# A recurrence with attention-like tiles and experts on one core: the expert planner re-paced, with periodic wide slots

### Which function is being tuned?

```python
def cell(h, x):                                   # GRU, 256 steps, 4 sequences, width 256
    gi, gh = x @ W_ih + b_ih, h @ W_hh + b_hh
    i_r, i_z, i_n = jnp.split(gi, 3, axis=-1); h_r, h_z, h_n = jnp.split(gh, 3, axis=-1)
    r, z = jax.nn.sigmoid(i_r + h_r), jax.nn.sigmoid(i_z + h_z)
    return (1.0 - z) * jnp.tanh(i_n + r * h_n) + z * h
h = scan(cell, cond, x)
y = bitlinear(h, w_gate, norm_gate)               # RMS norm, 8 bit activations, ternary weights
gate, up = jnp.split(y, 2, axis=-1)               # 704 each
x = x + bitlinear(gate * jax.nn.sigmoid(gate) * up, w_down, norm_down)
c = causal_depthwise_conv(x, cond, K=4)           # taps along time
scores = softmax(c @ gate_w.T)                    # 16 experts, top 6, renormalised
out = sum_e combine[:, e] * swiglu(c, w13[e], w2[e]) + swiglu(c, sw13, sw2)
x = x + out
```

### What does the change do?

Each expert product of 12 matmuls is dealt out one matmul at a time, not three, and every dependent piece stands at least one slot behind what it needs, the vector work included. An ordinary slot earns 1,680 columns and every sixteenth up to 6,144, ahead of which the "o" pieces are held back for three slots; behind slot 255 a slot still earns 2,048. A slot with under 1,536 columns is filled with matmuls that write unused columns of `bZ` or `bR`. The burst of 14 matmuls of 512 columns moves from the end of slot 87 to slot 88, behind the logits, and the first experts to slot 89. The last tile has its own, longer row of places (`LAST`), so its block's logits stand at slot 290 instead of 280. The weight preparation is dealt over slots by another rule.

```diff
 WIDE = Tile(1, 2, 3, 5, 6, 7, (8, 11, 14), 1, 1, 2, 3, 4, 18, 21, 22, 23, 24, 25, (26, 27, 28, 29), 30)
-TILE_AT = [CLOSE if n % 2 else WIDE for n in range(TILES)]
+LAST = Tile(2, 2, 3, 7, 7, 8, (9, 12, 15), 0, 0, 1, 1, 2, 17, 22, 22, 24, 26, 28, (29, 30, 31, 32), 33)
+TILE_AT = [LAST if n == TILES - 1 else CLOSE if n % 2 else WIDE for n in range(TILES)]
...
-BLOCK_AT = [STEPS * (2 * B + 2) + 24 for B in range(BLOCKS)]
+BLOCK_AT = [STEPS * (2 * B + 2) + TILE_AT[2 * B + 1].halo + 1 for B in range(BLOCKS)]
...
-PACE, BURST, FILL = 2048, 14, 512
+PACE, FAT, FAT_EVERY, TAIL_PACE, STREAM = 1680, 6144, 16, 2048, 1536
+BURST, FILL = 14, 512
...
 def expert_plan():
-    pe, at = {}, {name: {} for name in ("sig", "t", "t2", "a", "split", "result")}
-    gu = [Piece("gu", c, part) for c in range(CHUNKS) for part in range(4)]
+    never = 10 ** 6
+    pe, at = {}, {name: {} for name in ("u", "o", "c", "sig", "t", "t2", "a", "split", "result")}
+    done = lambda name, c, t: c < 0 or at[name].get(c, never) < t
+    gu = [Piece("gu", c, part) for c in range(CHUNKS) for part in range(12)]
     outs = [Piece("o", c, part) for c in range(CHUNKS) for part in range(3)]
     pairs = [NF * B + NSH + 2 * p for B in range(BLOCKS) for p in range(NR // 2)]
-    load, u_at = {}, {}
-    def vector(name, c, first):
-        t = max([first, *at[name].values()])
-        while load.get(t, 0) > 1 or load.get(t, 0) + attn_vector(t) > 2:
-            t += 1
-        load[t] = load.get(t, 0) + 1
-        at[name][c] = t
-        return t
-    t, credit = BLOCK_AT[0], 0
+    queue = {name: [c for c in range(CHUNKS) if name != "a" or c % NF >= NSH] for name in ("sig", "t", "t2", "a", "split")}
+    is_fat = lambda t: FAT_EVERY and t < T and (t - BLOCK_AT[0]) % FAT_EVERY == FAT_EVERY // 2
+    t, credit = BLOCK_AT[0] + 1, 0
     while outs:
-        credit += PACE - attn_columns(t)
         todo = pe.setdefault(t, [])
-        if pairs and pairs[0] + 1 in u_at and t >= u_at[pairs[0]] + 2 and t >= BLOCK_AT[pairs[0] // NF] + R_CT + 1:
+        credit += (FAT if is_fat(t) else PACE if t < T else TAIL_PACE) - attn_columns(t)
+        if pairs and done("u", pairs[0], t - 1) and t > BLOCK_AT[pairs[0] // NF] + R_CT:
             c = pairs[0]
-            if c % NF == NSH or at["a"].get(c - 1, t) < t:
-                pairs.pop(0)
-                todo.append(Piece("c", c, 0))
+            if c % NF == NSH or done("a", c - 1, t):
+                todo.append(Piece("c", pairs.pop(0), 0))
+                at["c"][c] = at["c"][c + 1] = t
                 credit -= 512
-                for d in range(2):
-                    at["split"][c + d] = vector("a", c + d, max(t, at["t2"][c + d])) + 1
         while True:
             o, g = outs[0] if outs else None, gu[0] if gu else None
-            if o and not t >= at["split"].get(o.chunk, t) + (2 if o.part == 2 else 1):
+            if o and not done("split", o.chunk, t - (o.part == 2)):
                 o = None
-            if o and o.chunk % NF == 0 and o.part == 0 and o.chunk and not t > at["result"][o.chunk // NF - 1]:
+            if o and o.chunk % NF == 0 and o.part == 0 and not done("result", o.chunk // NF - 1, t):
                 o = None
-            if g and not (t >= BLOCK_AT[g.chunk // NF] and (g.chunk < 2 or t > at["t2"].get(g.chunk - 2, t))):
+            if g and not (t > BLOCK_AT[g.chunk // NF] and done("t2", g.chunk - 2, t)):
                 g = None
-            pick = o if o and (not g or 4 * (3 * o.chunk + o.part) < 3 * (4 * (g.chunk - LAG) + g.part)) else g or o
-            if not pick or credit < (256 if pick.kind == "o" else 384):
+            if o and g and any(is_fat(t + k) for k in (1, 2, 3)):
+                o = None
+            pick = o if o and (not g or is_fat(t) or 12 * (3 * o.chunk + o.part) < 3 * (12 * (g.chunk - LAG) + g.part)) else g or o
+            if not pick or credit < (256 if pick.kind == "o" else 128):
                 break
-            credit -= 512 if pick.kind == "o" else 768
+            credit -= 512 if pick.kind == "o" else 256
             (outs if pick.kind == "o" else gu).pop(0)
             todo.append(pick)
-            c = pick.chunk
-            if pick.kind == "gu" and pick.part == 3:
-                u_at[c], at["sig"][c] = t, t + 1
-                vector("t2", c, vector("t", c, t + 1))
-                if c % NF < NSH:
-                    at["split"][c] = at["t2"][c] + 1
-            if pick.kind == "o" and pick.part == 2 and c % NF == NF - 1:
-                at["result"][c // NF] = t
+            if pick.kind == "gu" and pick.part == 11:
+                at["u"][pick.chunk] = t
+            if pick.kind == "o" and pick.part == 2:
+                at["o"][pick.chunk] = t
+                if pick.chunk % NF == NF - 1:
+                    at["result"][pick.chunk // NF] = t
         credit = min(credit, 512)
+        columns = attn_columns(t) + sum(256 if p.kind == "gu" else 512 for p in todo)
+        if t < T and columns < STREAM:
+            todo.append(Piece("fill", t, -(-(STREAM - columns) // 256)))
+        for _ in range(2):
+            c = queue["split"][0] if queue["split"] else None
+            if c is not None and done("t2" if c % NF < NSH else "a", c, t) and done("o", c - 2, t):
+                at["split"][queue["split"].pop(0)] = t
+        c = queue["sig"][0] if queue["sig"] else None
+        if c is not None and done("u", c, t) and done("split", c - 3, t):
+            at["sig"][queue["sig"].pop(0)] = t
+        room = (4 if is_fat(t) else 2 if t < T else 3) - min(1, attn_vector(t))
+        while room > 0:
+            ready = [(c, name) for name, after in (("a", "t2"), ("t2", "t"), ("t", "sig")) for c in queue[name][:1]
+                     if done(after, c, t + 1) and (name != "a" or done("c", c, t + 1))]
+            if not ready:
+                break
+            c, name = ready[0]
+            at[name][c] = t
+            queue[name].pop(0)
+            room -= 1
         t += 1
     return pe, {name: {t: [c for c in slots if slots[c] == t] for t in set(slots.values())} for name, slots in at.items()}
 PREP = NF + (NF + 1) // 2
 PREP_EARLY = 10
-PREP_AT = [*range(9, 29, 2), *[q for q in range(STEPS + 7, 3 * STEPS) if 5 <= q % STEPS < 19 or 22 <= q % STEPS < 26]][:PREP]
+PREP_AT = [*range(9, 29, 2), *[q for q in range(STEPS + 7, 3 * STEPS) if q % 3 != 1 and not STEPS + 26 <= q < STEPS + 30]][:PREP]
 GROUP = 2 * P
 GROUPS = T * NB // GROUP
 GI_AT = 3
...
                 if kind == "gu":
-                    g, xb = part // 2, B % 2
+                    (g, i), xb = divmod(part, 6), B % 2
...
-                    terms = [(wt, xp, k) for wt, xp in ((w13_hi, xc_hi), (w13_lo, xc_hi), (w13_hi, xc_lo)) for k in range(NC)]
-                    for i in range(3 * (part % 2), 3 * (part % 2) + 3):
-                        wt, xp, k = terms[i]
-                        mm = e.matmul(bM[c % 2][:, 256 * g:256 * g + 256], wt[:, f, g, k, :], xp[:, xb, k, :],
-                                      start=(i == 0), stop=(i == 5))
-                    if part % 2:
+                    wt, xp = ((w13_hi, xc_hi), (w13_lo, xc_hi), (w13_hi, xc_lo))[i // NC]
+                    mm = e.matmul(bM[c % 2][:, 256 * g:256 * g + 256], wt[:, f, g, i % NC, :], xp[:, xb, i % NC, :],
+                                  start=(i == 0), stop=(i == 5))
+                    if i == 5:
                         mm.then_inc(S["m_u" if g else "m_g"], 1)
...
+                if kind == "fill":
+                    bank, read = (bZ, "z_done") if c % 8 == 0 else (bR, "r_done")
+                    e.wait_ge(S[read], c + 1)
+                    for _ in range(part):
+                        e.matmul(bank[:, 256:512], identb[:, :], whh_hi[:, 0, 0:256], start=False, stop=False, skip_group_check=True)
...
                 for B, q in blocks_at(t):
                     router(q, B)
+                if t == BLOCK_AT[0]:
+                    burst()
                 for piece in PE_AT.get(t, ()):
                     experts(piece)
                 for n, s in tiles_at(t):
                     attn(s, n)
-                if t == BLOCK_AT[0] - 1:
-                    burst()
```

More of the change, by code:

```diff
@@ L292, in tiles_at @@
         def tiles_at(t):
-            return [(n, t - STEPS * (n + 1)) for n in range(TILES) if 0 <= t - STEPS * (n + 1) < STEPS]
+            return [(n, t - STEPS * (n + 1)) for n in range(TILES) if 0 <= t - STEPS * (n + 1) <= TILE_AT[n].halo]
         def blocks_at(t):
@@ L536, in experts @@
                             e.wait_ge(S["prep_lo"], PREP)
-                    if j == 0 and part == 1:
+                    if j == 0 and part == 4:
                         e.wait_ge(S["xlo_pool"], B + 1)
```

### What did one profiled run look like?

One profiled execution on the slowest core, in us unless ns is written; L12 is line 12 of the kernel. 1 busy time (PEld: TensorE's weight loads), 2 busy tenths in 40 slices (PEclk: granted clock), 3 DMA queues, 4 the chain that ended last, 5 costly groups with the idle time before them and its releaser, 6 DMA issues.

```text
span 777.1 us, 25484 instructions
## 1 busy us (share of the span) xinstructions
PE 720.6 (93%) x10539; PEld 649.8 (84%) x10540; DVE 403.3 (52%) x1705; ACT 262.0 (34%) x1177; POOL 258.6 (33%) x458
## 2 busy tenths in 40 slices
PE   7999857657999999999999999999999999879997
PEld 5889655545998989998999989998999998768996
DVE  4676565663554444554444544454454454446443
ACT  4454554542223322333223322242222323223332
POOL 0242476564121333234121214232322124343232
PEclk9555555556555555555555555555555555789999
DMA  8142342120000000000000000000000000000000
GB/s 302 52 138 97 106 122 84 57 62 29 3 2 2 29 3 2 2 3 30 2 16 2 2 29 3 2 2 29 2 23 2 3 2 3 1 1 15 1 1 14
DMA packets 12644, 24.80 MB, mean 32 GB/s; under 512 B 1984, under 2 KB 5184, under 8 KB 12400
## 3 DMA queue, kind: packets, MB, share of 16 engines
q1 hardware_dynamic: 12096, 22.38, 9.1%
q10 hardware_dynamic: 432, 0.79, 0.3%
HBM read 19.37 MB, written 3.80 MB: 30 GB/s over the span
## 4 chain that ended last, share of the span: by engine, by line
PE 85%; DVE 5%; ACT 3%; POOL 2%; issue 2%; DMA 1%; SPq 0%; ACTq 0%; DVEq 0%; POOLq 0%
PE bM L544 30%; PE bO L565 16%; PE bR L433 11%; PE bZ L433 10%; PE bN L449 4%; PE bN L433 3%; PE bC L554 2%; DVE h L820 2%; PE bM L419 2%; PE bA L490 2%; PE bA L503 1%; ACT h_mul L630 1%; PE bO L419 1%; ACT steps L633 1%; DVE h L823 1%
## 5 line engine op out<-in xcount | busy, mean ns | idle before, releaser
L433 PE MATMUL bR<-h,whh_hi 128*128 128x4 f16 x2048 | 157.7, 172 | 38.8 <-DVE h L820 32.2
L433 PEld LDWEIGHTS bR<-h,whh_hi 128*128 128x128 f16 x2048 | 124.0, 107 | 68.3 <-DVE h L820 45.1
L800 DVE TENSOR_TENSOR_SCAN n_sum<-n_mul,bN 128x24 f32<-128x24 f32 x256 | 51.8, 202 | 202.4 <-ACT n_mul L628 201.2
L544 PE MATMUL bM<-xc_hi,w_lo 128*128 128x256 f32 x400 | 152.2, 391 | 1.5 <-POOL xc_lo L1096 1.5
L628 ACT ACTIVATE n_mul<-bR 128x8 f32<-128x8 f32 x256 | 46.1, 180 | 293.4 <-PE bR L433 292.2
L1115 POOL TENSOR_TENSOR act_lo<-act,act_hi 128x256 fp32r<-128x256 f32 x100 | 73.6, 750 | 166.1 <-ACT act_hi L695 166.0
L544 PE MATMUL bM<-xc_hi,w_hi 128*128 128x256 f32 x400 | 117.3, 387 | 3.5 <-DVE act L980 3.4
L433 PE MATMUL bZ<-h,whh_hi 128*128 128x4 f16 x2048 | 117.6, 166 | 0.0
L544 PEld LDWEIGHTS bM<-xc_hi,w_lo 128*128 128x128 f32 x400 | 108.3, 276 | 5.2 <-issue 3.1
L544 PE MATMUL bM<-xc_lo,w_hi 128*128 128x256 f32 x400 | 110.1, 369 | 0.0
L433 PEld LDWEIGHTS bZ<-h,whh_hi 128*128 128x128 f16 x2048 | 101.6, 103 | 0.0
(11 more groups left out here) (200 smaller groups left out, 1352.3 us busy)
## 6 DMA issues: line engine op xcount, KB each, us to landing
stage<-in_w SPq DMA_DIRECT2D x37, 256.0 KB, 2.7
gi_scratch<-gis SPq DMA_DIRECT2D x7, 384.0 KB, 3.6
gi<-gi_scratch SPq DMA_DIRECT2D x7, 384.0 KB, 3.2
wgf<-in_wgT SPq DMA_DIRECT2D x1, 1408.0 KB, 10.5
xt<-in_xtok SPq DMA_DIRECT2D x8, 128.0 KB, 3.9
out<-x SPq DMA_DIRECT2D x8, 128.0 KB, 1.8
whf<-in_w_hh ACTq DMA_DIRECT2D x1, 768.0 KB, 4.7
wf<-in_w_ih SPq DMA_DIRECT2D x2, 384.0 KB, 6.8
```

Source lines behind the costliest of these rows:

```text
L433: mm = e.matmul(out_of(c), wt[:, k, g * D + c * P:g * D + (c + 1) * P], h16[:, part, 12 * k + 2:12 * k + 12:3], start=False, stop=False, s ...
L544: mm = e.matmul(bM[c % 2][:, 256 * g:256 * g + 256], wt[:, f, g, k, :], xp[:, xb, k, :], start=(i == 0), stop=(i == 5))
L800: e.tensor_tensor_scan(flat(n_sum[:, :, :]), flat(n_mul[:, :, :]), N[:, slot].rearrange("p c b e -> p (c b e)"), 0.0, ALU.mult, ALU.add).t ...
```

### How fast was the old version?

| | |
|---|---|
| median of three runs | 779.3 us (779.05 to 779.63) |
| profiled execution | 778.95 us |
| its span | 777.1 us |
| mean granted TensorE clock | 0.578 |
| TensorE busy | 720.6 us, 93% |
| VectorE busy | 403.3 us, 52% |
| ScalarE busy | 262.0 us, 34% |
| GpSimd busy | 258.6 us, 33% |
| chain of work that ended last | PE 85%, DVE 5%, ACT 3%, POOL 2% |

### What did the forecast say?

TensorE was taken as full at half clock from slot 88 to 256; at 2.05 us, 168 slots are 344 us, ten fat ones add 2.2 each: 367 for 475, 108 less; tail 7 more, giving 678 us, range 638 to 758.

### Faster or slower?

Run time went down by 5.3%.

The changed kernel takes 736.9 us (median of four, 732.1 to 746.7) for 779.2 us before: ratio 0.947, 95% interval 0.935 to 0.958. Measured a second time it took 739.9 us (median of six, 732.0 to 745.9) for 777.5 us, ratio 0.953, interval 0.946 to 0.961. So it is about 40 us faster where 101 us were forecast. The profiled execution took 732.1 us, its span is 730.3 us.

A forecast was written before the change was run, and what follows sets the result against it.

The forecast's parts named there:

- the clock then mostly holds: Slots 88 to 256: full clock, once raised, mostly lasts, so a slot takes 2.05 us and the stretch 367 for 475 us.
- the logits and the wait behind the old burst: After the old burst: clock lost some 7 us after its rise, behind the logits and a 0.84 us wait for xc_lo.
- Every fat slot should restore the clock: Every sixteenth slot: 6,144 columns are over 5 us of dense work at half clock, longer than the burst needed.
- the prices: Ordinary slot: 0.9 us of recurrence matmuls plus 6.6 256-column ones at 0.125 us (full clock), 0.25 (half); 2.05 us taken.
- the tail: After the recurrence slots: average pace falls from 2,048 to 1,959 columns, moving 15,000 columns there, 7 us more.
- if the clock falls again a few us after each fat slot, the time is about 745: Slots 88 to 256: alternative case with only short holds after wide slots, about 745 us; no chance of its own given.

### Why was the prediction wrong by more than half of the gain?

**The main cause.** The kernel became 40 us faster because TensorE runs part of the recurrence at full clock and ordinary slots hold fewer columns; 101 us were forecast because full clock was taken for nearly all slots. Of 156 ordinary slots behind the burst, 38 ran wholly at full clock (1.92 us), 112 at half (2.53 us). In the other six the clock changed. Had those 112 and the six mixed ones also cost 1.92 us, about 70 us more would be gone, to some 660 us, which is past the forecast of 678 us. What the span of the profiled execution gained (46.8 us) is 112 x 0.33 = 37 us from ordinary slots with fewer columns at half clock, 38 x 0.94 = 36 us from those at full clock, some 5 us from the rest, less 20 us for the ten wide slots and 10 us for a longer tail. Split by cause, each of the 150 ordinary slots saved 0.33 us by its fewer columns, 50 us in all, of which wide slots and tail took 30 back, and the 38 at full clock saved 0.61 us more each, 23 us. Two runs without wide slots and at the same average pace agree: with no stretch at full clock before slot 255 the new planner took 760.7 us, and with the burst, which held the clock for 61 us, 741.8 us.

**The step that failed: "the clock then mostly holds".** The prediction took it that full clock, once raised, would last through nearly all of the 168 slots; it lasted for 99 of the 420 us behind the burst. It was argued from the logits and the wait behind the old burst, the only fall between slots 87 and 255 that the old trace showed. With those gone the clock held for 24 us after the burst instead of 7, and then fell four slots behind a tile's start. Even the argument for the old fall is weak: with only the last tile's places changed, and burst, logits and wait where they were, the old kernel held the clock for 27 us in another trace and fell at the same slot, 100. Two things change how long it holds, both shown by runs. One is the number of columns: with a floor of 2,304 columns under every slot, and nothing else changed, the time at full clock rose from 99 to 218 us in the profiles, and the mean clock of every execution (0.670 to 0.738) lay above those of the changed kernel (0.630 to 0.657). Between 1,680 and 2,048 columns no such clear difference was measured. The other is the place of the wide slots: with these five slots later in the tile, and no other edit, the kernel took 706 us instead of 737 to 740 us, at a mean clock of 0.673 to 0.740. The first is dear: with 2,304 columns a slot took 3.06 us at half and 2.07 to 2.16 us at full clock, and a run that reached a mean clock of 0.79 between the burst and slot 255, against 0.62, took 738 us. The second costs nothing. Why the place matters, and so what ends each stretch, stays open.

**What stands behind a wide slot**, read from the traces and not tried by itself. GpSimd makes act_lo, the low part of an expert's activation, and ScalarE must have it before it may write the next activation. Timeline of the changed kernel in slot 130, two slots behind the wide slot 128, which is also a tile's first:

```profile
292.35 0.31 POOL L1059 TENSOR_SCALAR sm<-sm 128x1 f32<-128x1 f32 x1 [2.17 <-DVE sm L890]
...
292.89 0.57 POOL L1062 TENSOR_TENSOR sm<-sm,pw 128x1 f32<-128x1 f32 x1
...
294.09 0.27 POOL L1067 TENSOR_SCALAR sm<-sm 128x1 f32<-128x1 f32 x1
294.31 1.42 POOL L1138 TENSOR_TENSOR act_lo<-act,act_hi 128x256 fp32r<-128x256 f32 x2
295.07 0.38 ACT L723 ACTIVATE act<-bM 128x256 f32<-128x256 f32 x1 [2.07 <-POOL act_lo L1138]
295.09 0.80 PE L588 MATMUL bO<-w_hi,act_lo 128*128 128x256 f32 x2 [0.60 <-POOL act_lo L1138]
295.48 0.42 DVE L1000 TENSOR_TENSOR act<-bM,act 128x256 f32<-128x256 f32 x1 [1.91 <-ACT act L723]
...
296.51 0.22 ACT L656 ACTIVATE steps<-n_sum 128x16 f32<-128x16 f32 x1 [0.92 <-DVE n_sum L823]
```

GpSimd works through the tile's chain of one-column operations for 2.0 us, then through two act_lo, which the wide slot had bunched. ScalarE waits 2.07 us for the first of them, with the recurrence's own operations behind that in its program, and VectorE waits 1.91 us for ScalarE, so the next step of the recurrence comes late: the slot lasts 3.76 us with 1,536 columns. The clock falls within it, at 294.7 us, 6.8 us after it rose and 0.2 us after TensorE itself began a wait of 0.60 us.

In the run with the wide slots at places 5 and 21 of a tile, filled to 8,192 columns (716 us), the stretch after the burst ends at slot 120 instead. Just ahead of it, in slot 119 of its timeline:

```profile
251.67 0.70 ACT L683 ACTIVATE q2T<-bA 128x640 bf16<-128x640 bf16 x1 [0.94 <-PE bA L518]
252.27 0.26 ACT L684 ACTIVATE q2T<-bA 64x128 bf16<-64x128 bf16 x1
252.43 0.37 ACT L725 ACTIVATE act<-bM 128x256 f32<-128x256 f32 x1
252.69 0.18 ACT L653 ACTIVATE n_mul<-bR 128x8 f32<-128x8 f32 x1
252.75 0.18 ACT L655 ACTIVATE h_mul<-bZ 128x8 f32<-128x8 f32 x1
252.83 0.42 DVE L1002 TENSOR_TENSOR act<-bM,act 128x256 f32<-128x256 f32 x1 [1.56 <-ACT act L725]
```

ScalarE's copies of the transposes and a sigmoid, in a row, stand ahead of the recurrence's own n_mul; the slot lasts 3.38 us, and the one behind it has no expert columns. That these waits end the stretch is inferred from where the falls stand in the profiles, not isolated, and not every fall has such a wait: in the 4 us ahead of the first fall of the changed kernel, at 212.8 us, TensorE is never shown idle for more than 0.1 us.

**"Every fat slot should restore the clock"** was wrong in part. The plan could not fill them: they got 3,584 to 6,144 columns, 4,992 on average, since the plan lets only two chunks be in flight in bM and act_hi. Of eight that began at half clock five raised it. Filled up to 8,192 columns all nine did, and the kernel still took 758 us with them at the old places, so this was not what cost the forecast its gain.

**Right: the prices.** An ordinary slot at full clock was put at 2.05 us and took 1.92 to 2.00; at half clock the prediction's own terms give 0.9 + 6.6 x 0.25 = 2.55 us, and it took 2.53. The recurrence's matmuls do start at the same rate at either clock (35 starts in 1 us at 1.00, 34 to 36 at 0.50). The Trainium skill, in the page "TensorE: Matmul & The Clock Gate", section "Wait — 56ns, not 53.3ns?", gives a floor of about 25 ns from start to start however small a matmul is; the trace agrees, with 26 to 29 ns from start to start among the recurrence's matmuls.

**Under-sized: the tail.** It was put at 7 us longer, for 15,000 columns, and is 10.4 us longer. The wide slots' shortfall brought the real work down to 1,874 columns a slot, from 2,046, so 172 x 168 = 29,000 columns moved behind slot 255, at 20 us / 161 / 256 = 0.49 ns each 14 us. That it grew by less is not explained in full; of the old tail 11.0 us ran at half clock, of the new one 7.8. The last tile's new places are not in it: alone in the old kernel they left the tail at 110.2 us.

**What the sum left out or weighed too low.** The weight preparation, dealt over other slots, came with 4 us less up to slot 87 (0.7 us of it stands before slot 0). No run isolates it, but up to slot 87 it is all that differs in the program, and slots 0 to 86 took 162.8 us in both profiles of the change and 165.5 to 166.6 us in three of the old planner. And the case "if the clock falls again a few us after each fat slot, the time is about 745" was in the prediction with no row against it: that is roughly what happened, and it is why the range of 638 to 758 us holds the measured 737 us, which the sum does not reach. This case deserved the larger chance, since the old trace showed one hold only between slots 87 and 255, of 7 us, and none that lasted through a tile.

**The part of each piece**, by medians of runs with pieces taken out: new planner and pace without burst and wide slots 760.7 us (18 us less than 779.2, of which some 4 us are the burst itself, and 8 us less than the mean of those executions of the old kernel that took 763 to 771 us); with the burst behind the logits 741.8 us (19 us less again); with wide slots at 1,680 columns 737 to 740 us (2 to 5 us, not clear of the spread); with the wide slots five slots later 706 us (31 to 34 us less again).

### What carries over to other kernels?

Count a gain from a faster clock only for the stretch that a trace shows it held, and ask where in the rest of the work each thing that raises it stands: here dense stretches of nearly the same size were worth 2 to 5 us at a tile's start and some 36 us five slots later. Price added columns in slots at either clock: 2,304 columns a slot raised the mean clock from 0.62 to 0.79 and gained nothing. When a planner promises a budget, read what it really placed, here 4,992 of 6,144 columns.

### What did the runs show of the hardware?

The clock stayed at half, and fell, while TensorE was shown busy: over 99% of the 470 us in which it never rose (760.7 us run), and all of 212 to 214 us in the changed kernel, around the fall. In these slots 32 of some 40 matmuls are 4 or 8 columns wide. Both levels of the clock were seen at such a busy share: in the 741.8 us run TensorE is shown busy throughout from 210 to 240 us at full clock and from 250 to 260 us at half, so the busy share of a profile does not tell which clock was granted. The Trainium skill, "TensorE: Matmul & The Clock Gate", section "HAM oscillation — how this bites in real kernels", lays such falls to long idle gaps of TensorE. The traces do not agree: from 186 us to slot 255 of the 760.7 us run TensorE has no idle gap over 0.3 us, and in the changed kernel the longest between the burst and slot 255 is 1.8 us, with none over 0.1 us in the 4 us ahead of the fall at 212.8 us. Here the measurement decides.

Executions of one program differ by 14 us for the change (732 to 746 us) and by 34 us with the wide slots moved (686 to 721 us), and the fastest have the highest mean clock (0.657 and 0.740, against 0.630 in the slowest of the change and 0.673 in the slowest with the wide slots moved). Where the clock never rose before slot 255 they differ by 3 us (759.6 to 762.4 us). The same page, section "What's actually happening", says that the watch on activity runs free of the kernel's start. That fits the spread; no run here controls it.
